# Layers of a small language model: fp16 halves turned by DMA, and a new order of TensorE's and GpSimd's work

### Which function is being tuned?

```python
# token mixer: inverse transform of 32 mixed modes, residual, norm, MLP, norm
x = irfft(out_ft, n=T) + residual
x = layernorm(x, ln1_g, ln1_b)
h = gelu(x @ mlp_w1 + mlp_b1)               # 256 -> 1024
x = x + h @ mlp_w2 + mlp_b2                 # 1024 -> 256
h = layernorm(x, ln2_g, ln2_b)
# attention: norm, projections, short convolution, gates
x = _layernorm(h)
q, k, v = (silu(_short_conv_1d(x @ W + b, conv)) for each of q, k, v)
alpha, beta = sigmoid(x @ Wa + ba), sigmoid(x @ Wb + bb)
out_gate = silu(x @ Wg + bg)
# then the delta-rule scan over T, group norm, output projection, quantised FFN
```

### What was edited?

Five things change, all in `layers`. The two turnings of halves leave TensorE: SyncE issues one transposing DMA per half pair, from `x2_halves` and `xn_halves` straight to `x2t` and `xnt`, whose layout follows the DMA; the copies by VectorE and ScalarE go. The banks `p_t` become `p_z`, and the projections use `p_inv` and `p_z` in turn, so that six of them stand ahead of the wait for the rows' sum. The modes of the next item are turned (in `p_y[1]`) between the projections. MLP down waits for each slice of `hid` by itself. GpSimd's two long stages are cut into six in another order, and on VectorE three convolutions instead of four stand ahead of the split of `xn`, and the work after the MLP ahead of the split of `x2`.

```diff
-        x2t = s.sb("x2t", [P, H2, 2, W], FP16)
+        x2t = s.sb("x2t", [P, 2, NT, H2, P], FP16)
-        xnt = s.sb("xnt", [P, H2, 2, W], FP16)
+        xnt = s.sb("xnt", [P, 2, NT, H2, P], FP16)
-        p_t = [s.ps(f"p_t{i}", [P, 2, 512], FP16) for i in range(2)]
+        p_z = [s.ps(f"p_z{i}", [P, 512]) for i in range(2)]
-        p_proj = p_inv + p_y + p_inv + p_y + p_y[0:1]
+        p_proj = p_inv + p_z + p_inv + p_z + p_y[0:1]
+        p_modes = p_y[1]
...
+                def turn_x2(i, slot):
+                    sp.wait_ge(x2_split, done(i))
+                    sp.wait_ge(up_done, done((i - 1) * HK + HK - 1))
+                    sp.sem_inc(s_gate, 1)
+                    sp.dma_start(x2t[:].rearrange("p k j h t -> p (k j h) t"), x2_halves[:, slot].rearrange("p k j n -> p (k j n)"),
+                                 transpose=True).then_inc(x2_turned, 16)
+                def turn_xn(i, slot):
+                    sp.wait_ge(xn_split, done(i))
+                    sp.wait_ge(proj_done, done((i - 1) * USES + USES - 1))
+                    sp.sem_inc(s_gate, 1)
+                    sp.dma_start(xnt[:].rearrange("p k j h t -> p (k j h) t"), xn_halves[:, slot].rearrange("p k j n -> p (k j n)"),
+                                 transpose=True).then_inc(xn_turned, 16)
...
-                turns(sp, [(store_qkv, 3), (store_gates, 2), (store_hidden, 1)], NP)
+                turns(sp, [(turn_xn, 2), (turn_x2, 0), (store_qkv, 3), (store_gates, 2), (store_hidden, 1)], NP)
...
-                turns(pool, [(third_norm, 3), (copy_modes, 0), (front, 1), (second_norm, 2)], NP)
+                turns(pool, [(third_norm, 3), (copy_modes, 0), (first_scales, 1), (second_scales, 2), (shift_x3, 1), (shift_h, 2),
+                             (shift_x3_again, 1), (add_output_bias, 2)], NP)
...
-                def copy_x2(i, slot):
...
                 def convolve_first(i, slot):
-                    convolve(i, range(4))
+                    convolve(i, range(3))
                 def convolve_rest(i, slot):
-                    convolve(i, range(4, NQ))
+                    convolve(i, range(3, NQ))
                 turns(dve, [(copy_modes_turned, 0), (third_stats, 2), (front, 0), (convolve_first, 3), (split_xn, 2),
-                            (convolve_rest, 3), (front_scale, 0), (after_mlp, 1), (copy_x2, 0), (scale_h, 1)], NP)
+                            (convolve_rest, 3), (after_mlp, 1), (front_scale, 0), (scale_h, 1)], NP)
...
-                def copy_xn(i, slot):
...
-                turns(act, [(load_residual, 0), (mlp, 1), (last_norm, 2), (first_norm, 0), (copy_xn, 2), (activate, 3),
+                turns(act, [(load_residual, 0), (mlp, 1), (last_norm, 2), (first_norm, 0), (activate, 3),
                             (project_first, 2), (second_norm, 1), (project_rest, 2), (take_gates, 2)], NP)
...
                 def mlp_up(i, slot):
-                    pe.wait_ge(x2t_ready, done(i))
-                    pe.wait_ge(mix_t_ready, done(i))
+                    pe.wait_ge(x2_turned, stored_to(i + SLOTS))
...
                         for k in range(HK):
+                            if j == 0:
+                                pe.wait_ge(gelu_done, done(i * HK + k))
...
                 def mlp_down_first(i, slot):
-                    pe.wait_ge(gelu_done, done(i * HK + HK - 1))
                     pe.wait_ge(x4_ready, done(i - 1))
-                    pe.wait_ge(ab_ready, done(i - 2))
...
                 def project(i, uses):
-                    pe.wait_ge(xnt_ready, done(i))
+                    pe.wait_ge(xn_turned, stored_to(i + SLOTS))
                     for n in uses:
-                        if 4 <= n < USES - 1:
+                        if n == 2:
+                            pe.wait_ge(ab_ready, done(i - 1))
+                        elif n == 3:
+                            pe.wait_ge(gate_ready, done((i - 1) * H2))
+                        elif 4 <= n < USES - 1:
                             pe.wait_ge(pre_ready, done(i * NQ + n - 4))
-                        elif n == USES - 1:
-                            pe.wait_ge(ab_ready, done(i))
...
                 def project_first(i, slot):
-                    project(i, range(2))
+                    project(i, range(NQ))
                 def project_rest(i, slot):
-                    project(i, range(2, USES))
-                turns(pe, [(turn_modes, 0), (inverse, 0), (mlp_up, 1), (mlp_down_first, 1), (turn_xn, 2),
-                           (mlp_down_rest, 1), (turn_x2, 0), (drained, 0), (project_first, 2), (summed, 1), (project_rest, 2)], NP)
+                    project(i, range(NQ, USES))
+                turns(pe, [(inverse, 1), (mlp_up, 2), (mlp_down_first, 2), (mlp_down_rest, 2), (drained, 1),
+                           (project_first, 3), (summed, 2), (turn_modes, 0), (project_rest, 3)], NP)
```

More of the change, by code:

```diff
@@ L619, in layers @@
         x3_scaled, x3_ready, x3b_ready = s.sem("x3_scaled"), s.sem("x3_ready"), s.sem("x3b_ready")
-        x2_turned, x2t_ready = s.sem("x2_turned"), s.sem("x2t_ready")
+        x2_turned, xn_turned = s.sem("x2_turned"), s.sem("xn_turned")
         up_done, gelu_done, down_done, x4_ready = s.sem("up_done"), s.sem("gelu_done"), s.sem("down_done"), s.sem("x4_ready")
@@ L623, in layers @@
         h_stored = s.sems("h_stored")
-        xn_turned, xnt_ready = s.sem("xn_turned"), s.sem("xnt_ready")
         proj_done, pre_ready, conv_step, conv_done, silu_done = (s.sem("proj_done"), s.sem("pre_ready"),
@@ L628, in layers @@
         conv_stored, gate_stored, ab_stored = s.sems("conv_stored", NQ), s.sem("gate_stored"), s.sem("ab_stored")
-        v_gate, p_gate = s.sem("v_gate"), s.sem("p_gate")
+        v_gate, p_gate, s_gate = s.sem("v_gate"), s.sem("p_gate"), s.sem("s_gate")
         rows_loaded, w2_loaded = s.sem("rows_loaded"), s.sem("w2_loaded")
@@ L638, in _ @@
                     sp.sem_inc(sm, 16)
+                for sm in (x2_turned, xn_turned):
+                    sp.sem_inc(sm, 16 * SLOTS)
                 sp.dma_start(ident[:], d["ident"]).then_inc(loaded, 16)
@@ L710, in copy_modes, with first_scales, second_scales, shift_x3 @@
                         .then_inc(mix_copied, 1)
-                def front(i, slot):
+                def first_scales(i, slot):
                     norm_scales(0, i)
+                def second_scales(i, slot):
+                    norm_scales(1, i)
+                def shift_x3(i, slot):
                     pool.wait_ge(rows_loaded, 32)
@@ L717, in front, with shift_x3_again @@
                     nc.gpsimd.tensor_tensor(x3[:, slot], x3[:, slot], row(1), ALU.add).then_inc(x3_ready, 1)
+                def shift_x3_again(i, slot):
                     pool.wait_ge(x3_ready, done(i))
@@ L721, in front, with shift_h, add_output_bias @@
                     nc.gpsimd.tensor_tensor(x3b[:, slot], x3[:, slot], row(2), ALU.add).then_inc(x3b_ready, 1)
-                def second_norm(i, slot):
-                    norm_scales(1, i)
+                def shift_h(i, slot):
                     pool.wait_ge(h_scaled, done(i))
                     nc.gpsimd.tensor_tensor(h[:, slot], h[:, slot], row(4), ALU.add).then_inc(h_ready, 1)
+                def add_output_bias(i, slot):
                     pool.wait_ge(h_ready, done(i))
@@ L733, in third_norm @@
                     norm_scales(2, i)
-                turns(pool, [(third_norm, 3), (copy_modes, 0), (front, 1), (second_norm, 2)], NP)
+                turns(pool, [(third_norm, 3), (copy_modes, 0), (first_scales, 1), (second_scales, 2), (shift_x3, 1), (shift_h, 2),
+                             (shift_x3_again, 1), (add_output_bias, 2)], NP)
             @block.vector
             def _(dve):
-                for sm in (mix_t_ready, x2t_ready, x2_ready, x2_split, xn_split, x3_scaled, x4_ready, h_scaled, conv_done):
+                for sm in (mix_t_ready, x2_ready, x2_split, xn_split, x3_scaled, x4_ready, h_scaled, conv_done):
                     dve.sem_inc(sm, HEAD_START)
@@ L784, in copy_modes_turned @@
                     dve.wait_ge(inverted, done(i - 1))
-                    nc.vector.tensor_copy(mix_t[:], p_h[0][:, 0:D]).then_inc(mix_t_ready, 1)
-                def copy_x2(i, slot):
[L789 to L793, removed]
+                    nc.vector.tensor_copy(mix_t[:], p_modes[:, 0:D]).then_inc(mix_t_ready, 1)
                 def low_half(sems, i, slot, x, halves):
@@ L798, in low_half @@
                     dve.wait_ge(high, done(i))
-                    dve.wait_ge(turned, done(i - SLOTS))
+                    dve.wait_ge(turned, stored_to(i))
                     nc.vector.scalar_tensor_tensor(out=halves[:, slot, 1], in0=x, scalar=ROW_SCALE, in1=halves[:, slot, 0],
@@ L860, in convolve_first @@
                 def convolve_first(i, slot):
-                    convolve(i, range(4))
+                    convolve(i, range(3))
                 def convolve_rest(i, slot):
-                    convolve(i, range(4, NQ))
```

(15 more changed lines are left out.)

### Where does the old version spend its time?

One profiled execution on the slowest core, in us unless ns is written; L12 is line 12 of the kernel. 1 busy time (PEld: TensorE's weight loads), 2 busy tenths in 40 slices (PEclk: granted clock), 3 DMA queues, 4 the chain that ended last, 5 costly groups with the idle time before them and its releaser, 6 DMA issues. The chain is left out here.

```text
span 3897.6 us, 62334 instructions
## 1 busy us (share of the span) xinstructions
PE 3583.1 (92%) x15631; PEld 2275.7 (58%) x15631; DVE 3267.2 (84%) x4490; ACT 2107.4 (54%) x4287; POOL 2425.0 (62%) x2914
## 2 busy tenths in 40 slices
PE   6868999999999999669999999999999999999698
PEld 5655565555556556335555555555555555566587
DVE  7745777777677677679999999999999999999598
ACT  3215666666666666544454554454545545545474
POOL 6713433433333333168888888888888888877474
PEclk9989999999999999879999999999999999999899
DMA  5511334333333333430011110111101111100795
GB/s 159 158 47 44 83 66 82 83 66 79 85 66 78 87 66 75 85 112 24 24 46 32 33 38 24 46 32 33 42 19 46 32 43 32 22 18 0 235 306 172
DMA packets 647540, 275.08 MB, mean 71 GB/s; under 512 B 544929, under 2 KB 585634, under 8 KB 647458
## 3 DMA queue, kind: packets, MB, share of 16 engines
q1 hardware_dynamic: 620162, 251.37, 24.9%
q10 hardware_dynamic: 23200, 18.61, 1.9%
q0 software_dynamic: 4096, 4.20, 0.6%
HBM read 137.80 MB, written 136.31 MB: 70 GB/s over the span
## 5 line engine op out<-in xcount | busy, mean ns | idle before, releaser
L1481 ACT ACTIVATE scan_S<-scan_S,scan_alpha 128x256 f32<-128x256 f32 x2048 | 790.1, 448 | 849.1 <-DVE scan_Sq L1564 540.4
L1354 POOL TENSOR_TENSOR scan_uk<-scan_u,scan_qk 128x512 f32<-128x512 f32 x1024 | 1106.1, 1101 | 78.9 <-POOL scan_u L1344 69.5
L1711 PE MATMUL scan_S<-scan_uk,scan_ident 128*128 128x512 f32 x2048 | 1027.4, 617 | 53.8 <-ACT scan_S L1481 32.5
L1723 PEld LDWEIGHTS scan_p_o<-scan_Sq,scan_ident 128*128 128x128 f32 x4096 | 780.1, 190 | 323.6 <-issue 243.4
L1723 PE MATMUL scan_p_o<-scan_Sq,scan_ident 128*128 128x256 f32 x4096 | 969.0, 380 | 0.0
L1554 DVE TENSOR_TENSOR scan_Sk<-scan_S,scan_qk 128x1024 f32<-128x1024 f32 x512 | 626.2, 1223 | 34.3 <-PE scan_S L1711 33.5
L1558 DVE TENSOR_REDUCE scan_r<-scan_Sk 128x64 f32<-128x1024 f32 x512 | 626.8, 1224 | 17.6
L1564 DVE TENSOR_TENSOR scan_Sq<-scan_S,scan_qk 128x1024 f32<-128x1024 f32 x512 | 620.9, 1213 | 2.0 <-PE scan_S L1711 1.9
L1711 PEld LDWEIGHTS scan_S<-scan_uk,scan_ident 128*128 128x128 f32 x2048 | 344.7, 189 | 474.1 <-POOL scan_uk L1354 361.8
L1034 PE MATMUL lay_p_y<-lay_w,lay_hid 128*128 128x256 f32 x2048 | 457.2, 381 | 33.1 <-ACT lay_hid L949 31.3
L1034 PEld LDWEIGHTS lay_p_y<-lay_w,lay_hid 128*128 128x128 f32 x2048 | 384.1, 190 | 98.4 <-issue 48.7
(11 more groups left out here) (220 smaller groups left out, 4390.7 us busy)
## 6 DMA issues: line engine op xcount, KB each, us to landing
scratch_qkv<-lay_conv_out SPq DMA_DIRECT2D x378, 128.0 KB, 3.4
scan_qk<-scratch_qkv SPq DMA_DIRECT2D x128, 256.0 KB, 2.8
scratch_residual<-emb_x SPq DMA_DIRECT2D x64, 256.0 KB, 2.1
lay_res<-scratch_residual ACTq DMA_DIRECT2D x32, 512.0 KB, 4.3
scratch_hidden<-lay_h_out SPq DMA_DIRECT2D x32, 512.0 KB, 3.7
scratch_gate<-lay_gate SPq DMA_DIRECT2D x32, 512.0 KB, 4.6
scan_v<-scratch_qkv SPq DMA_DIRECT2D x64, 256.0 KB, 3.6
fin_o<-scratch_o SPq DMA_DIRECT2D x64, 256.0 KB, 4.6
```

The source lines that it names most:

```text
L1354: nc.gpsimd.tensor_tensor(uk[x][:, gs], us, over_d(1, slot, at, t), ALU.mult).then_inc(uk_ready[x], 1)
L1481: last = nc.scalar.activation(S[x][:, g], S[x][:, g], ACT.Copy, scale=alpha[:, x * GC + g, bass.ds(n, 1)])
L1711: last = nc.tensor.matmul(S[x][:, bank * 2:bank * 2 + 2].rearrange("p g e d -> p (g e d)"), ident[:], uk[x][:, bank * 2:bank * 2 + 2].rear ...
L1723: last = nc.tensor.matmul(p_o[slot][:, 0:2 * G * DH], ident[:], Sq[:, slot, e].rearrange("p t g d -> p (t g d)"), start=(e == 0), stop=(e ...
```

### How fast was the old version?

| | |
|---|---|
| median of three runs | 3897.47 us |
| profiled execution, its time | 3899.39 us |
| profiled execution, its span | 3897.6 us |
| TensorE busy in the span | 3583.1 us (92%) |
| VectorE busy in the span | 3267.2 us (84%) |
| 500 to 1500 us of the span, all in `layers`: TensorE busy | 944.60 us |
| the same: VectorE, ScalarE, GpSimd busy | 722.95, 684.34, 379.38 us |
| the same: granted TensorE clock, DMA share | 1.00, 0.36 |

### What was predicted before the run?

TensorE was taken to set the layers' pace: 4.5 us an item removed, about 1 us kept back, so 3.5 us, 112 us over 32 items, less some 5 us at the ends, gives 3790 us, between 3760 and 3880.

### Did it help?

The kernel now needs 3.4% less time.

The kernel after takes 3765.74 us (median of four runs, 3765.41 to 3766.56), beside 3898.23 us before (four runs, 3895.95 to 3901.8): a ratio of 0.9663, 95% interval 0.9651 to 0.9675, or 132.5 us less. The profiled execution took 3765.64 us, its span is 3763.8 us. The scan's first step on GpSimd starts at 1565.7 us instead of 1698.1, 132.4 us sooner, so all of the gain lies ahead of the scan. Between 500 and 1500 us, 23 turns of the loop, from the first matmul of one inverse transform to that of the 24th, are 100.3 us shorter (their records run from 534.7 to 1402.4 us, before from 517.6 to 1485.6): 4.36 us an item, 42.05 us before and 37.69 after.

The account below looks back on a forecast made before the run.

Parts of the forecast that it names:

- first step: In the layers, time taken from TensorE's queue comes off the 42.7 us item, as long as no other chain takes over.
- The step that failed: In the layers, the copies on VectorE and ScalarE and GpSimd's order were claimed to be off TensorE's path.
- The gelu term: MLP down's wait on TensorE for the last gelu goes: 25.0 us in all, 1.1 us an item.
- The modes' term: The inverse's wait on TensorE for the copied modes goes: 16.6 us in all, 0.7 us an item.
- The mis-sized term: About 1 us an item kept back from the 4.5 us for waits that the new order brings.
- The 5 us for the pipeline's ends: Of the 112 us over 32 items, say 5 us are lost at the pipeline's ends.
- The hiding of the DMAs: Transposing DMAs of 4 to 8 us hide in 8.9 us of room for xn, about 9 us for x2.
- The forecast way to the other side: Turning DMA takes 12 us or more, or queues behind SyncE's stores: item 1.5 us longer, about 3945 us; slower, chance 0.18.

### Why was the prediction right, and where its reasons were not?

**The main cause.** TensorE set the pace of the layers, and the change takes 4.36 us an item out of its queue and its waits (42.05 us an item before, 37.69 after). In 1000 us of the layers, some 23.5 items, these went: the transposes of the halves, 49.9 us, 2.1 us an item; the wait of MLP down for the last gelu, 25.0 us; the wait of the transposes for their split, 13.7 us; and of the wait of the inverse transform for the modes, 16.6 us, all but 4.9. Over 31 turns of the loop 4.36 us an item are 135 us; 132.5 us were measured. But the largest part, the transposes, came off in full only together with the new banks and orders: with the turning DMAs alone, everything else left as before, the kernel gained 10.4 us.

**The prediction's first step** was that time taken from TensorE's queue comes off the item as long as no other chain takes over. The way was right: 3790 us were forecast, 3765.74 measured, within the range. The chain that the condition spoke of was there, though, and right behind TensorE. With the turning DMAs alone the projections in the banks `p_y` waited 2.1 us an item, as much as the transposes had taken: 37.1 of 49.9 us for ScalarE's copy of the small projection (the one for alpha and beta), the rest for the rows' sum behind the MLP. The chain runs from that sum over VectorE's statistics, GpSimd's two shifts and the scales to ScalarE's second norm (the one behind the MLP) and its copies.

**The step that failed** is "the copies on VectorE and ScalarE were off this path, and GpSimd's order too". The trace of the kernel before agrees as far as it goes: no wait of TensorE there ended with GpSimd. The forecast carried this over to the new kernel, where the orders are on the path: with the old orders of GpSimd and VectorE the new kernel kept 90.7 of its 132.5 us, and with GpSimd's old order alone it was 74.5 us slower than before. Engines with 10 us and more to spare an item were on the path all the same: the share of busy time says nothing of where in the item the work stands. GpSimd's second-norm scales, under 2 us of work, stood behind two shifts of 2.35 us each. Of the copies no run tells anything by itself.

**The banks** were not in the sum. The prediction spoke of waits that the new order brings, not of those that it prevents. With the old banks and only two projections ahead of the sum the new kernel kept 82.5 us: 50 us hang on them. The worths of the single parts (10 us for the DMAs alone, 35 for the gelu, 14 for the modes, 50 for banks, 42 for orders) add up to 151 us and not to 132.5, and need not add up: the first was added to the kernel before, the others were taken out of the new one, and the parts lean on one another. So it was in part luck that the sum came close: it took banks and orders as worth nothing, and without either of them the gain was 82.5 or 90.7 us, short of the 107 forecast.

**The gelu term was right**: 1.1 us an item, 35 us, were forecast; with the wait for the last gelu put back alone the new kernel lost 35 us. **The modes' term was too large**: 0.7 us an item, 22 us, against 14 measured when the modes were turned straight ahead of the inverse again. The forecast took the wait to go to nothing; 4.9 us over 24 items stayed, since VectorE now copies the modes behind its scaling of `h`, which waits for ScalarE's second norm.

**The mis-sized term** is the 1 us an item that was held back for new waits. 4.5 us were listed as removed, 4.36 came off, so the new order cost about 0.1 us net instead of 1; that difference, over 32 items, is 28 us, and makes the miss of 24 us. The 5 us for the pipeline's ends were near: 32 items at 4.36 us are 139.5 us, 7 us more than measured. The item of 42.7 us that the prediction read was also a long one; the mean is 42.05 us.

**The hiding of the DMAs was right.** About 9 us of room for each turning and 4 to 8 us of price were forecast; the room is 7.3 us for `xn` and 7.5 us for `x2`, less than forecast, the turning of `x2` lands in 4.3 us, and in the loop TensorE waits for neither. The forecast way to the other side, a DMA of 12 us or more, did not happen.

Two things stay open. How the 42 us divide between VectorE's new order and GpSimd's is not known: GpSimd's alone, taken back, makes a wait that the kernel before did not have, and VectorE's alone was not taken back. And the landing of the turned `xn` has no figure in the trace.

### What carries over to other kernels?

Before counting on time taken from the busiest engine, follow the next chain that ends at the same place and see how much slack it has: here it had almost none, and 2.1 us an item came back as waits for a sum and for a PSUM bank, until the banks and the orders were others. On an engine with time to spare, put the short operation that others wait for ahead of the long ones that nobody waits for yet, and when the order of one engine changes, go over the order of the engine that feeds on it. Let a consumer wait for each slice by itself where its first pass goes through the slices one by one: here that alone was worth 35 us.

### What did the runs show of the hardware?

A transposing DMA is longer to issue than a plain one: 1.48 and 2.00 us on SyncE's queue in the timeline of the kernel after, where the 512 KB store of the hidden rows took 0.36 us at 1034.66. The 64 turnings added 133,120 packets to SyncE's queue (620,162 to 753,282) and 33.56 MB, 2,080 packets and 0.52 MB each; the DMA share of the stretch rose from 0.36 to 0.55, and with it no wait for a store appeared on TensorE.

GpSimd's small operations took longer beside two of VectorE's large ones. In the timeline of the kernel after the two first ones of the second norm took 0.94 and 1.07 us (1017.35 and 1018.35), while VectorE split `x2` (until 1018.23) and scaled it (until 1019.37); each ended 0.05 or 0.06 us after VectorE's operation. The same operation took 0.19 us at 1031.31 in that kernel, beside VectorE's statistics, and 0.19 us with the DMAs alone, while VectorE stood idle. It looks as if GpSimd was held until VectorE was done; no run tests that. It lengthens the very chain that the new order shortens.

TensorE's clock fell after its 4.3 us of idling in the run with GpSimd's old order alone. Stretches of one item, kernel with that order (stretch, us; busy us and instructions of PE, PEld, DVE, ACT, POOL; granted clock; DMA share; GB/s), and behind them the group of the inverse, 500 to 1500 us:

```profile
1007.10:1019.35 12.25, 12.25 (x57) 5.30 (x55) 5.61 (x13) 3.74 (x5) 5.99 (x5) 1.00 0.52 87
1019.35:1023.67 4.32, 0.00 (x0) 0.00 (x1) 1.56 (x2) 3.91 (x7) 0.80 (x3) 0.83 0.91 170
1023.67:1027.00 3.33, 3.33 (x12) 1.70 (x13) 1.41 (x4) 2.76 (x4) 3.15 (x2) 0.50 1.23 232
1027.00:1037.60 10.60, 10.60 (x46) 4.63 (x45) 9.72 (x24) 5.44 (x7) 5.83 (x10) 0.90 0.31 110
```

```profile
L1001 PE MATMUL lay_p_inv<-lay_mix_t,lay_idft 64*128 64x256 f32 x176 | 45.9, 670 | 94.1 <-DVE lay_mix_t L809 94.1
```

The granted clock is 1.00 (2.4 GHz) before the gap and 0.50 (1.2 GHz) after it. The inverse took 2.09 us instead of 1.14 and MLP up 12.17 instead of 10.55: 2.6 us lost to the clock on top of the 4.3 us of the wait. It is so in every item: the wait is 94.1 us over 22 items, and a matmul of the inverse takes 670 ns in the mean, against 402 in the kernel after. That is why the kernel with GpSimd's old order came out 207 us worse than the change and not the 160 us that were expected from the later second norm alone. The Trainium skill, page "TensorE: Matmul & The Clock Gate", "Part 1: The HAM clock gate", states that the clock of an idle array drops to 1.2 GHz; the trace agrees, at 0.50.
